# A condition network whose first product is formed from seven half-size block products in three of its four chunks

## The edit

Chunks 2 to 4 of the condition network of each super block (`SEVEN`, numbered 1 to 3 in the code) compute the first product by Strassen's scheme. The 512 x 512 weight block and the 512 x 1024 attention output are cut in halves both ways; seven products of their sums and differences replace the eight products of blocks. A half-size product is 256 hidden features by 512 tokens with 256 contracted, run as two tiles of 128 rows with two contraction blocks, so a chunk has 14 tiles of 6 matmuls where it had 8 of 12. GpSimd forms the sums of attention blocks once a super block, and the sums of weight blocks once a chunk; ScalarE and VectorE split them into high and low parts. ScalarE copies three of the seven products out of PSUM, and VectorE merges all seven into the four blocks of hidden features (`kept`). The order in which the output tiles take their terms follows the order in which these blocks become ready. `kept` lies in the place of `acc`, whose content goes to HBM and comes back in every super block (`spill`). The C weights of the first mixing chunk are split at the end of the last condition chunk in every super block; before, that was done in chunk 1 of the first super block and in the last mixing chunk of the super block ahead for the others.

```diff
+    SEVEN = range(1, CH)
+    FACTORS = ((0, 0), (6, 2), (2, (1, 1)), (4, 4), (1, (0, 0)), (5, 1), (3, 3))
+    M_BANK = ((0, 1, 2, 3, 4, 5, 6), (7, 0, 1, 2, 3, 4, 5))
+    CORNER = ((3, 3, 0, 0), (5, 1, 1, 0), (7, 2, 0, 1), (8, 0, 1, 1))
+    O_BANK = ((4, 5, 6, 7), (6, 7, 4, 5))
+    HIGHS = 5 + 6 * len(SEVEN) + 2 * KD
+    PRODUCTS = [2 * len(FACTORS) if c in SEVEN else 2 * KD for c in range(2 * CH)]
+    SUMS_O, SUMS_A = KD + 5, 5
     S_BANK = (4, 7)
     SPOT = (range(TT), (0, 2, 4, 6, 1, 3, 5, 7))
...
         HIDDEN = HTILES * SB
+        a_hi = sb("a_hi", [P, 7, 2, BN], F32R, at=where["w_hiA"])
+        a_lo = sb("a_lo", [P, 5, 2, BN], F32R, at=where["w_hiA"] + 7 * 4 * 2 * BN)
+        corner_lo = sb("corner_lo", [P, 2, 2, BN], F32R, at=where["probsT0"])
+        part = 4 * 2 * 512
+        sum_hi = [sb(f"sum_hi{i}", [P, 2, 512], F32R, at=where["xc_hi"] + part * i if i < 4 else places["first_c"]) for i in range(5)]
+        sum_lo = [sb(f"sum_lo{i}", [P, 2, 512], F32R, at=where["xc_lo"] + part * i if i < 4 else places["first_c"] + part)
+                  for i in range(5)]
...
                 for c in range(CH):
                     load_a(s, 2 + c, units_a[1 + c])
-                    if s == 0 and c == 0:
-                        load_bc(s, 2, 0, units_c[0])
-                    load_bc(s, 2 + c, 1, units_b[1 + c])
+                    if c == CH - 1:
+                        load_bc(s, 2 + c, 0, units_c[0])
+                        sp.wait_ge(merged, merged_before(s, CH))
+                        sp.wait_ge(gelu_done, HTILES * s + TILES * CH)
+                        sp.wait_ge(spilled, 16 * (2 * s + 1))
+                        sp.dma_start(acc[:].rearrange("p k n -> p (k n)"), spill).then_inc(spilled, 16)
+                    load_bc(s, 2 + c, c // (CH - 1), units_b[1 + c])
                 for c in range(CH):
                     if c < CH - 1 or more:
                         load_a(s, 2 + CH + c, units_a[1 + CH + c] if c < CH - 1 else fold_m)
-                        load_bc(s, 2 + CH + c, 1 + c, units_c[(c + 1) % CH])
-                        load_bc(s, 2 + CH + c, 2 + c, units_b[1 + CH + c] if c < CH - 1 else fold_v)
+                        if c < CH - 1:
+                            load_bc(s, 2 + CH + c, 1 + c, units_c[c + 1])
+                        load_bc(s, 2 + CH + c, min(2 + c, CH), units_b[1 + CH + c] if c < CH - 1 else fold_v)
...
@@ -1215,6 +1260,51 @@
                         pe.wait_ge(olo_done, TILES * s + KD * (q + 1))
                     hidden(s, c, q, lambda j, n: unit_terms("A", j, o_hi, o_lo, n))
+            def condition_seven(s, c):
+                pe.wait_ge(lo_done["A"], NA * s + c + 2)
+                if c == 1:
+                    pe.wait_ge(clo_done, (5 + TILES) * s + 5)
+                low = [a_lo[:, i] for i in range(5)] + [corner_lo[:, i] for i in range(2)]
+                for u in range(2):
+                    for i, (w, x) in enumerate(FACTORS):
+                        if (u, i) == (0, 4):
+                            pe.wait_ge(acc_done, HTILES * s + TILES * c - 1)
+                        if (u, i) == (0, 5):
+                            pe.wait_ge(acc_done, HTILES * s + TILES * c)
+                        if u and i in (1, 3):
+                            pe.wait_ge(merged, merged_before(s, c) + 4 + i)
+                        terms = []
+                        for k in range(2):
+                            ms = slice(u * P, (u + 1) * P)
+                            if isinstance(x, tuple):
+                                right = (o_hi[:, 2 * x[0] + k, cols(x[1])], o_lo[:, 2 * x[0] + k, cols(x[1])])
+                            else:
+                                right = (sum_hi[x][:, k, :], sum_lo[x][:, k, :])
+                            terms.append(((a_hi[:, w, k, ms], low[w][:, k, ms]), right))
+                        product(pe, bank[M_BANK[u][i]], terms).then_inc(hid_mm, 1)
+            def out_seven(s, c):
+                pe.wait_ge(lo_done["B"], NBU * s + c + 2)
+                tile_at = HTILES * s + TILES * c
+                for half in range(2):
+                    pe.wait_ge(hlo_done, tile_at + 2 + 4 * half)
+                    for r in range(KD):
+                        if half == 0:
+                            pe.wait_ge(merged, merged_before(s, c) + (8, 9, 15, 16)[r])
+                        for k in (half, half + 2):
+                            (lh, ll), (rh, rl) = unit_terms("B", r, h_hi, h_lo, 0)[k]
+                            pe.matmul(bank[O_BANK[1][r]], lh, rh, start=(k == 0), stop=False)
+                            pe.matmul(bank[O_BANK[1][r]], lh, rl, start=False, stop=False)
+                            part = pe.matmul(bank[O_BANK[1][r]], ll, rh, start=False, stop=(k == 3))
+                        if half:
+                            part.then_inc(out_mm, 1)
+                pe.wait_ge(hlo_done, tile_at + TILES)
+                for r in range(KD, TILES):
+                    pe.wait_ge(acc_done, tile_at + r - 3)
+                    product(pe, bank[O_BANK[1][r % 4]], unit_terms("B", r % KD, h_hi, h_lo, 1)).then_inc(out_mm, 1)
             def mix(s, c):
                 pe.wait_ge(lo_done["A"], NA * s + c + 2)
...
-                    condition(s, c)
-                    out_tiles(s, c, range(TILES))
+                    if c in SEVEN:
+                        condition_seven(s, c)
+                        out_seven(s, c)
+                    else:
+                        condition(s, c)
+                        out_tiles(s, c, range(TILES))
                 for c in range(CH, 2 * CH - 1):
...
@@ -1416,12 +1510,48 @@
                     act.wait_ge(av_mm, TILES * s + KD * n + k + 1)
                     act.activation(o_hi[:, k, cols(n)], bank[4 * n + k], ACT.Identity, bias=bp[:, k:k + 1]).then_inc(ohi_done, 1)
+            def sums_high(s):
+                act.wait_ge(summed, sums_before(s, 1))
+                for i in range(5):
+                    act.activation(sum_hi[i][:], sum_raw[i][:], ACT.Copy).then_inc(chi_done, 1)
+            def corners_high(s, c):
+                raw = w_raw[0].rearrange("p (k n) -> p k n", k=KD)
+                act.wait_ge(raw_in[0], 16 * (NA * s + c + 2))
+                act.activation(a_hi[:, 5], raw[:, 0:2, 0:BN], ACT.Copy)
+                act.activation(a_hi[:, 6], raw[:, 2:4, BN:2 * BN], ACT.Copy).then_inc(hi_done["A"], 1)
+            def mixed_high(s, c):
+                act.wait_ge(summed, sums_before(s, c + 1))
+                act.activation(a_hi[:, 0:5], a_raw[:], ACT.Copy).then_inc(hi_done["A"], 1)
+            def keep(s, c, u):
+                if c == 1 and u == 0:
+                    act.wait_ge(spilled, 16 * (2 * s + 1))
+                for i in range(3):
+                    act.wait_ge(hid_mm, products_before(s, c) + 7 * u + i + 1)
+                    act.activation(kept[u][i][:], bank[M_BANK[u][i]], ACT.Copy).then_inc(chi_done, 1)
+            def chunk_seven(s, c):
+                for q in range(TILES):
+                    u = q // 4
+                    if q % 4 == 0:
+                        keep(s, c, u)
+                    ready, m, i, n = CORNER[q % 4]
+                    j = 2 * i + u
+                    at = HTILES * s + TILES * c + q + 1
+                    act.wait_ge(merged, merged_before(s, c) + 8 * u + ready)
+                    act.wait_ge(hlo_done, at - 2)
+                    act.activation(g[q % 2][:], kept[u][m][:], ACT.Gelu, bias=cb1[:, c * KD + j:c * KD + j + 1]).then_inc(gelu_done, 1)
+                    act.wait_ge(gelu_done, at)
+                    act.activation(h_hi[:, j, cols(n)], g[q % 2][:], ACT.Copy).then_inc(hhi_done, 1)
             def chunk(s, c):
                 for q in range(TILES):
                     n, j = q % NH, q // NH
                     at = HTILES * s + TILES * c + q + 1
                     bias_at = cb1[:, c * KD + j:c * KD + j + 1] if c < CH else mb1[:, (c - CH) * KD + j:(c - CH) * KD + j + 1]
-                    act.wait_ge(hid_mm, at)
+                    act.wait_ge(hid_mm, products_before(s, c) + q + 1)
                     if at > 2:
                         act.wait_ge(hlo_done, at - 2)
                     act.activation(g[q % 2][:], bank[q % 4], ACT.Gelu, bias=bias_at).then_inc(gelu_done, 1)
...
                 if s == 0:
                     act.wait_ge(first.stored[7], first.stored_all(7))
                 for c in range(CH):
-                    chunk(s, c)
-                    split("A", NA * s + c + 3)
-                    if s == 0 and c == 0:
-                        split("C", 3)
+                    if c in SEVEN:
+                        chunk_seven(s, c)
+                    else:
+                        chunk(s, c)
+                    if c + 1 in SEVEN:
+                        corners_high(s, c + 1)
+                        if c == 0:
+                            sums_high(s)
+                        mixed_high(s, c + 1)
+                    else:
```

(165 more changed lines are left out.)

## The program it belongs to

```python
q = x @ Wq
k = x @ Wk
v = x @ Wv
attn = softmax(einsum('btd,bTd->btT', q, k) * scale)
attn_out = einsum('btT,bTd->btd', attn, v) @ Wp + bp
cms_out = gelu(attn_out @ cW1 + cb1) @ cW2 + cb2        # 512 -> 2048 -> 512
cms_out = cms_out + target_embed
concat = concatenate([attn_out, cms_out], axis=-1)
modifier = gelu(concat @ mW1 + mb1) @ mW2 + mb2         # 1024 -> 2048 -> 512
out = clip(x + cms_out + modifier, 0.0, 1.0)
```

## Baseline

| what | value |
|---|---|
| median of three runs | 2440.1 us |
| the profiled execution's own time | 2438.82 us |
| its span | 2437.0 us |
| TensorE (PE) busy | 2388.0 us, 98% |
| VectorE (DVE) busy | 991.7 us, 41% |
| ScalarE (ACT) busy | 871.2 us, 36% |
| GpSimd (POOL) busy | 377.3 us, 15% |
| mean granted TensorE clock | 0.995 of full speed |
| chain that ended last | PE 96%, DVE 1%, issue 1%, POOL 1% |

### One profiled run, no edit

The page is one execution under the profiler, slowest core; times in us unless marked ns, Lnnn a source line. Parts: engine busy times, 40 slices in busy tenths (PEclk is TensorE's granted clock), DMA queues, the critical chain, the costliest instruction groups (busy, mean ns, idle before and its releaser), DMA issues.

```text
span 2437.0 us, 27621 instructions
## 1 busy us (share of the span) xinstructions
PE 2388.0 (98%) x11223; PEld 1985.3 (81%) x11223; DVE 991.7 (41%) x1360; ACT 871.2 (36%) x1235; POOL 377.3 (15%) x332
## 2 busy tenths in 40 slices
PE   8999999999999999999999999999999999999995
PEld 5878888888888888888888888888888888888884
DVE  5764434222333343223343342224433322257767
ACT  4664333222433232223243232223433222236762
POOL 2686000000010000000000000000100000007897
PEclk9999999999999999999999999999999999999997
DMA  6442111211011112110211111112111111152212
GB/s 221 177 182 78 70 47 40 87 52 52 35 70 52 52 52 77 45 52 26 96 38 49 52 54 60 43 52 87 52 52 35 70 52 52 36 189 89 91 70 91
DMA packets 42192, 175.39 MB, mean 72 GB/s; under 512 B 5698, under 2 KB 10306, under 8 KB 27476
## 3 DMA queue, kind: packets, MB, share of 16 engines
q1 hardware_dynamic: 36452, 144.26, 16.7%
q0 software_dynamic: 5616, 29.36, 3.2%
HBM read 145.82 MB, written 27.79 MB: 71 GB/s over the span
## 4 chain that ended last, share of the span: by engine, by line
PE 96%; DVE 1%; issue 1%; POOL 1%; ACT 0%; DMA 0%; POOLq 0%; DVEq 0%; ACTq 0%
PE pair L71 23%; PE pair L73 23%; PE pair L72 23%; PE pair L1234 2%; PE pair L1226 2%; PE pair L1224 2%; PE pair L1232 2%; PE pair L1233 2%; PE pair L1225 2%; PE pair L616 2%; PE pair L614 2%; PE pair L615 2%; PE pair L542 2%; PE pair L1201 1%; PE pair L1185 1%
## 5 line engine op out<-in xcount | busy, mean ns | idle before, releaser
L1599 DVE TENSOR_TENSOR h_lo<-g,h_hi 128x512 fp32r<-128x512 f32 x256 | 179.5, 701 | 744.9 <-ACT h_hi L1429 744.6
L1427 ACT ACTIVATE g<-pair,bias_cols 128x512 f32<-128x512 f32 x256 | 176.5, 690 | 648.2 <-PE pair L73 411.8
L71 PE MATMUL pair<-h_hi,w_hiB 128*128 128x512 f32 x1024 | 399.0, 390 | 0.0
L73 PE MATMUL pair<-h_hi,w_loB 128*128 128x512 f32 x1024 | 398.4, 389 | 0.0
L72 PE MATMUL pair<-h_lo,w_hiB 128*128 128x512 f32 x1024 | 398.4, 389 | 0.0
L71 PE MATMUL pair<-o_hi,w_hiA 128*128 128x512 f32 x768 | 299.1, 390 | 0.0
L73 PE MATMUL pair<-o_hi,w_loA 128*128 128x512 f32 x768 | 298.8, 389 | 0.0
L72 PE MATMUL pair<-o_lo,w_hiA 128*128 128x512 f32 x768 | 298.8, 389 | 0.0
L1382 ACT ACTIVATE w_hiB<-w_raw 128x2048 fp32r<-128x2048 f32 x36 | 69.1, 1919 | 529.3 <-PE pair L73 504.8
L1822 POOL COPY acc<-xr 128x1024 f32<-128x1024 f32 x16 | 15.9, 1035 | 1349.7 <-PE pair L1262 1349.7
L73 PEld LDWEIGHTS pair<-h_hi,w_loB 128*128 128x128 f32 x1024 | 192.2, 188 | 40.1
(11 more groups left out here) (291 smaller groups left out, 4177.6 us busy)
## 6 DMA issues: line engine op xcount, KB each, us to landing
w_raw<-in_units_a SPq DMA_DIRECT2D x32, 1024.0 KB, 5.0
w_raw<-in_units_b SPq DMA_DIRECT2D x32, 1024.0 KB, 4.8
w_raw<-in_units_c SPq DMA_DIRECT2D x16, 1024.0 KB, 4.8
x<-stage SPq DMA_DIRECT2D x32, 256.0 KB, 2.1
x_tok<-x SPq DMA_DIRECT2D x12, 512.0 KB, 7.4
last_wd_raw<-in_w_packed SPq DMA_DIRECT2D x12, 512.0 KB, 3.7
x<-first_x SPq DMA_DIRECT2D x5, 1024.0 KB, 3.8
w_raw<-fold_m SPq DMA_DIRECT2D x4, 1024.0 KB, 6.8
```

The lines of the kernel that those rows point to most:

```text
L71: pe.matmul(out, lh, rh, start=(i == 0), stop=False)
L73: last = pe.matmul(out, ll, rh, start=False, stop=(i == len(terms) - 1))
L1427: act.activation(g[q % 2][:], bank[q % 4], ACT.Gelu, bias=bias_at).then_inc(gelu_done, 1)
L1599: v.tensor_tensor(h_lo[:, j, cols(n)], g[q % 2][:], h_hi[:, j, cols(n)].bitcast(F32), ALU.subtract).then_inc(hlo_done, 1)
```

## Timing with the edit

New time over old: 1.0083, so slower.

The changed kernel takes 2461.0 us (median of four runs, 2459.36 to 2461.78) against 2440.1 us before: a ratio of 1.0083, 95% interval 1.0066 to 1.0100. It is 20.9 us slower, and 1 us beyond the top of the stated range (2460).

A forecast was written before the change was run, and what follows sets the result against it. TensorE was taken to bound the kernel from first condition chunk to last mixing chunk. 2440 - 33 saved + 36 for waits and merges gave about 2444 us, likeliest 2446 with uncounted small hops; range 2433 to 2460.

The forecast's parts named there:

- The saving of 32.6 us: Condition chunks, first product: 84 matmuls instead of 96, twelve chunks save 144 at 0.227 us, 32.6 us, all on the path.
- The wait for the block sums: Ahead of chunk 2, TensorE idles about 4.0 us: tile's end 0.2, accumulation 0.69, low part of block sums about 2.95.
- The wait for the C weights: Ahead of the first mixing chunk, their split waits for the last accumulation: 0.2 + 0.69 + 2.36, about 3.3 us.
- the price of a wait, 8.4 us per super block: Each super block was to lose 8.4 us through the waits around chunk 2 and the first mixing chunk; four lose 34.
- fit under: GpSimd's nine wide sums, about 22 us at 2.45 us each, were to fit under the 43 us of chunk 1.
- the 0.2 us a chunk allowed for the merges: Merges nearly keep pace with the fourteen products; 0.2 us a chunk for first output tiles needing the last merged banks.
- the 1.1 us for the low parts of the condition output: After chunk 4, B weights and four low parts end at about 15.3 us, TensorE's work at 14.3: another 1.1 us.
- Waits and merges: Total added time in the core layer: 34 us lost in four super blocks plus 2 for merges, 36 us.
- the likeliest time of 2446: Whole kernel: about 2444 us from the sum, made 2446 by small hops not counted.

## Afterwards

### Why the forecast missed, and where the time went

The main cause: in every super block the change puts three new waits in front of a TensorE that had none, and behind nine of the twelve TensorE ran at half its clock for a while. The waits cost 35.6 us and the slow stretches 14.3 us, against 32.6 us saved; the kernel took 2461.0 us instead of 2440.1. With all three waits taken away (the C weights and the sums of weight blocks given their low parts earlier, and zeros written in place of GpSimd's sums of attention blocks) and the seven products, their merges and the trip of the running sum through HBM still in place, the kernel took 2407.9 us, 33.1 us under the kernel before.

- **The saving of 32.6 us was right.** TensorE set the pace through the whole core layer (from its first matmul of the first condition chunk to its last of the last mixing chunk), and 144 matmuls fewer at 0.227 us each came back in full once nothing waited: the core layer took 32.64 us less than in the kernel before.
- **The wait for the block sums was right in kind and size as idle time**: forecast 4.0 us per super block, measured 3.67 us. VectorE forms the low part of the sums of weight blocks for chunk 2 only after the last accumulation of chunk 1, which needs TensorE's last tile.
- **The wait for the C weights was right as idle time too**: forecast 3.3 us, measured 3.23. With those weights split four accumulations earlier the kernel took 2439.8 us, level with the kernel before.
- **The step that failed is the price of a wait, 8.4 us per super block.** It counted idle time alone and took TensorE to go on at its old pace, so the slow clock behind a wait stood at nothing; with it, and with a wait that was not forecast, the waits cost 12.5 us per super block (49.9 us in four). Matmuls came 0.43 us apart after the waits, 0.227 before, and the granted clock over the next 4.3 us was 0.60 to 0.66: a stretch at 1.2 GHz instead of 2.4 GHz, 1.72 us lost behind a wait of 3.5 us and 1.43 us behind one of 3.1 us. With TensorE kept at work through the wait for the C weights on 14 unused matmuls, the clock stayed at 1.00 in all four super blocks, although the wait ended no sooner. That shows that the idle time lets the clock fall. What the clock is worth is not read from that kernel's time (2456.2 us, one run), as a new wait and another slow stretch took most of it back: the core layer was 0.92 us shorter. With the wait taken away the core layer gained 18.78 us, the idle time (12.9) and the slow stretches (5.8) together. The Trainium skill (TensorE: Matmul & The Clock Gate, section "What's actually happening") says that a gate ahead of the array passes half or all of the clock pulses by how busy the array has recently been; the trace agrees, with a granted clock of 0.50 inside a slow stretch and 1.00 outside it.
- **GpSimd's additions do not "fit under" TensorE.** That they fit was the second step to fail. They do end in time for their own readers, as forecast. But while they run, VectorE's low parts of chunk 1 take 2.77 us each instead of 0.70, and TensorE waits 1.99 us more per super block for them, 8 us in all, with one slow stretch. With the additions replaced by writes of the same tiles the low parts took 0.69 us, TensorE's wait was gone, and the kernel took 2451.3 us, 9.7 us less; 6.9 of these lie in the core layer, where slow stretches behind the other waits were longer. The Trainium skill (SBUF — State Buffer, section "Who interferes with whom") says that a VectorE instruction with two inputs in SBUF contends with a GpSimd instruction that reads SBUF, and not with one that only writes it. The trace agrees on both halves, and VectorE's accumulations, with one operand in PSUM, stayed at 0.69 us beside the additions.
- **Two small terms did not come**: the 0.2 us a chunk allowed for the merges (no wait of TensorE for a merge is in the trace), and the 1.1 us for the low parts of the condition output. The latter was hidden by the slow clock of the half chunk ahead of it; with the clock kept up it appeared as 0.5 us.
- **That the idle time as a whole came out as forecast is luck.** Waits and merges were put at 36 us, and the waits measured 35.6. But 8.0 us of them are the wait for the hidden features, which the forecast did not have, and its other terms were 8.4 us too high (4.4 for the condition output, 2.4 for the merges, 1.6 for the two waits it named). So the 15 us above the likeliest time of 2446 are about what the slow clock cost: 14.3 us in the core layer, and 1.4 ahead of it, where a longer wait of TensorE was followed by one more slow stretch.

### What to carry to other kernels

On an engine that never waits, work taken away is gained in full only if no wait is put in its place: look for every low part, split or load that is queued behind the last result of the stage before, and move it ahead of the last few. Price a new wait of TensorE as its idle time plus the slow stretch that may follow, in the changed kernel 1.4 to 1.7 us behind a wait of 1.8 to 3.5 us, and up to 3.0 us in another of these kernels. Where slow stretches fall and how long they last differed from kernel to kernel, so read an experiment's trace and not its time alone. Before work is handed to an idle GpSimd, ask which instructions of VectorE with both operands in SBUF run beside it, and whether something waits for them.

### What the runs showed of the hardware

- Waits of 3.1 to 3.5 us dropped TensorE to 1.2 GHz in all eight cases of the changed kernel, and in 22 of 24 over the four kernels that kept such waits. One of 3.5 us did not in the kernel with the earlier split (granted clock 1.00 behind it, 0.60 to 0.65 behind its three siblings), and one of 3.1 us did not in the kernel with writes in place of GpSimd's additions. Waits of 1.8 to 1.9 us did so in 5 of 12 (granted clock 0.57 against 1.00). Whether such a wait costs the clock too varied from case to case. Where it did, it cost 1.4 to 1.7 us, and in three cases of the kernel with writes 2.7 to 3.0 us, with a granted clock of 0.50 to 0.52 over 6 us.
- VectorE was slowed where it met GpSimd: from 0.70 to 2.77 us for a low part of 128x512, about the length of one addition of GpSimd (2.4 to 2.85 us for 128x1024), so that seven low parts took the time of seven additions. That GpSimd was slowed too is not shown: the addition at 254.62 us took 2.82 us although a low part ran beside it for only a fifth of that.
